# Gated cross-attention and a mixture of experts on one core: when the last three quads are routed

## The chip, the cores and the metric

The kernel runs on one core of a Trainium2 chip. A core has a matrix engine (TensorE, PE in the profile, its weight loads PEld), three engines for element-wise work (VectorE, DVE; ScalarE, ACT; GpSimd, POOL) and SyncE (SP), which issues transfers. Each engine runs its own instruction stream strictly in order, and streams meet by semaphores: an instruction can wait until a counter has reached a value. The metric is the device time of one execution, in microseconds.

## The reference, cut to what matters

8192 tokens (128 sequences of 64) of width 128 go through a gated cross-attention block of 16 heads and then a gated feed-forward block with eight experts, of which each token uses the best two.

```python
x = x + jnp.tanh(g_xattn[0]) * xattn(_layernorm(x), ctx, ctx, ...)   # 16 heads, keys masked
h = _layernorm(x)
logits = h @ router_w + router_b
topk_p, topk_i = jax.lax.top_k(softmax(logits), 2)                   # two of 8 experts
topk_p = topk_p / topk_p.sum(-1, keepdims=True)
moe = sum(combine[e] * (gelu((h @ w1[e] + b1[e]) * gate[e]) @ w2[e] + b2[e]) for e in range(8))
shared = (gelu((h @ sw1 + sb1) * sgate) @ sw2 + sb2) * sigmoid(shared_weight)
y = moe + shared
x = x + jnp.tanh(g_ffn[0]) * (layernorm(y) * ln_g + ln_b)
```

## The kernel before

The program has three stages, each in a block of its own with a barrier behind it: `attention`, `experts` and `combine`. The barrier is line 190: every engine finishes its stream (a DRAIN record), and the next block begins when all have.

The attention works on 64 tiles of 128 tokens. Four tiles are a quad; there are NQ = 16 quads. All engines run over the same list of tile steps n, each written as (q, u) with n = 4q + u. In step n TensorE makes the scores of tile n, transposes the probabilities of tile n-1, multiplies the values of tile n-2 and projects tile n-3; VectorE takes the maxima of tile n, the reciprocal of the sums (`rsum`) and the product `aT` of tile n-2, and adds tile n-3 to `x_all` (line 592); ScalarE does the exponential of tile n-1 and copies its transposes (`PT`, line 881) and the transposed maxima (`mT`, line 948), which TensorE's `subtract` (line 409) needs. The list goes on for sixteen steps after the last scores (n = 63), for the rest of the pipeline.

Into these steps the routing of a finished quad is woven, in this chain:

- normalisation: 14 small steps on VectorE, each of which needs the one before (`norms`, lines 610 to 641), for the mean and inverse deviation of a quad, and in the same instructions for another quad's first normalisation
- `xn2` on ScalarE (line 926), four instructions. Two buffers alternate by quad, so `xn2` of quad q waits until the scatters of quad q-2, which read the same buffer, have landed (`scattered`)
- four transposes on TensorE (line 484), the copy `x2T` (line 955), the logits (line 490), `LT` (line 958) with a store of `x2T`, one transpose back (line 472)
- `copy_logits` and twelve choice steps on VectorE (`route_a`, lines 651 to 683), again a chain
- `prefix` on TensorE (lines 450 and 454), which counts tokens ahead, `positions` (690, 694) and `route_b` (699 to 724) on VectorE, whose end, `slots`, says where each row goes
- eight scatters on POOL (line 179), which send 128 rows each to the experts' lists in DRAM. A group of them waits for `slots` (`rb_step`) and for the values of tile n-2 (`att_done`).

What runs in which step is written out in the code: the tables `FIRST` and `THEN` weave normalisation and choice of two quads between the attention's instructions (the word `place` numbers the gaps between these in a step), and the `if u == ...` lines do the rest. Quad q is normalised in (q+1, 3) and (q+2, 0), its logits are made in (q+2, 1) to (q+2, 3), it is chosen in (q+2, 3) and (q+3, 0), placed in (q+3, 1), and its scatters go three, three and two in (q+3, 2), (q+3, 3) and (q+4, 0). The eight of the last quad stand in the experts' block, ahead of everything else there on POOL.

`prepare` (lines 761 to 772) multiplies the shared expert's and the experts' weights with gates, six VectorE instructions; it stands in (16, 1). In the experts' block all engines wait for the lists: SP waits for every scatter (line 1101) before it loads the first rows.

Of the kernel before, what the change touches and what calls it, by code (L numbers as in the profile page):

```python
# [26 lines left out]
P = 128  # L27
# [155 lines left out]
def attention(nc, a, NT, lists, m):  # L183
# [6 lines left out]
    with ExitStack() as ctx:  # L190
# [102 lines left out]

        LOADS = 2
# [72 lines left out]
        def _(pe):  # L367
# [89 lines left out]

            def feed_a(u, par, q):

                if u == 1 and exists(q + 1, NQ):  # L460
                    need(pe, xn_ready, q + 1, per=QT, total=NQ)
                    need(pe, kT_ready, q + 1, total=NQ)
                    for t in range(QT):
                        i = pe.transpose(f_ps[:, t * P:(t + 1) * P], xn[:, t * P:(t + 1) * P], ident)
                    i.then_inc(xT_done, 1)
                if u == 2 and exists(q + 1, NQ):
                    need(pe, xT_ready, q + 1, total=NQ)
                    need(pe, x2T_ready, q - 2, total=NQ)
                    pe.matmul(f_ps[:, :], wq, xT[:, :], start=True, stop=True).then_inc(q_done, 1)
                if u == 3 and exists(q - 2, NQ):  # L470
                    need(pe, LT_ready, q - 2, total=NQ)
                    pe.transpose(f_ps[:, 0:P], LT[:, :], ident).then_inc(lgT_done, 1)

            def feed_b(u, j, par, q):
                if u == 0 and exists(q + 1, NQ):
                    p2 = quad_loaded(pe, j, par, 1)
                    need(pe, v_ready, q, per=4, total=NQ)
                    pe.matmul(f_ps[:, :], wk, cT[:, p2, :], start=True, stop=True).then_inc(k_done, 1)
                if u == 1 and exists(q - 2, NQ):
                    need(pe, xn2_ready, q - 2, per=QT, total=NQ)  # L480
                    need(pe, xT_ready, q + 1, total=NQ)
                    need(pe, lg_copied, q - 3, total=NQ)
                    for t in range(QT):
                        i = pe.transpose(f_ps[:, t * P:(t + 1) * P], xn2[:, par, t, 0:D], ident)
                    i.then_inc(x2T_done, 1)
                if u == 2 and exists(q - 2, NQ):
                    need(pe, x2T_ready, q - 2, total=NQ)
                    need(pe, q_ready, q + 1, per=2, total=NQ)
                    for t in range(QT):
                        i = pe.matmul(f_ps[32 * t:32 * t + 32, 0:P], rw,  # L490
                                      x2T[:, par, t * P:(t + 1) * P], start=True, stop=True)
                    i.then_inc(lg_done, 1)
                if u == 3 and exists(q + 1, NQ):
                    need(pe, q_ready, q + 1, per=2, total=NQ)
                    need(pe, lg_copied, q - 2, total=NQ)
                    for t in range(QT):
                        i = pe.matmul(f_ps[:, t * P:(t + 1) * P], cT[:, 1 - par, t * P:(t + 1) * P], wv,
                                      start=True, stop=True)
                    i.then_inc(v_done, 1)

            def step(j):
                for v in range(2 * QT):
                    par, u = v // QT, v % QT
                    q = j * 2 + par
                    n = j * 2 * QT + v
                    if u == 1 and exists(q - 3, NQ):
                        need(pe, aT_ready, n - 3)
                        need(pe, x2_ready, n - 4)
                        prefix(q - 3)
                    if exists(n - 3, NT):  # L510
                        project_out(n - 3, (u - 3) % QT)
                    if exists(n, NT):
                        scores(n, u, par, q)
                    feed_a(u, par, q)
                    if exists(n - 2, NT):
                        if u == 2:
                            need(pe, v_ready, q, per=4, total=NQ)
                        if u == 1 and exists(q - 3, NQ):
                            need(pe, pref_copied, q - 3, per=2, total=NQ)
# [14 lines left out]
        def _(ve):  # L534
# [239 lines left out]
            def norms_and_routes(*which):  # L774
                def run(j, par, q, at):
                    for kind, i in which:
                        if kind == "n" and q + at <= NQ + 1:
                            norms(i, q + at, (par + at) % 2)
                        if kind == "r" and exists(q + at - 3, NQ):
# [14 lines left out]

            def between(place, j, u, par, q):
                if u == 0:
# [8 lines left out]
                elif u == 1:  # L805
                    if exists(q - 3, NQ):
                        if place == 0:
                            positions(0, q - 3)
                            positions(1, q - 3)
                        elif place == 1:  # L810
                            route_b(0, q - 3, 1 - par)
                        elif place >= 3 and place != 6:
                            route_b({3: 1, 4: 2, 5: 3, 7: 4}[place], q - 3, 1 - par)
                        if place == 7:
                            route_b(5, q - 3, 1 - par)
# [12 lines left out]
                else:  # L828
                    if place == 1 and exists(q + 1, NQ):
                        add_bias(q + 1)  # L830
                    if place == 4 and exists(q - 2, NQ):
# [4 lines left out]
            def step(j):  # L836
                for v in range(2 * QT):
# [26 lines left out]
                    if (q, u) == (NQ, 1):  # L864
# [7 lines left out]
        def _(ac):  # L872
# [18 lines left out]

            def spread_keys(q, p2, which):
# [6 lines left out]
            def step(j):  # L899
                for v in range(2 * QT):  # L900
# [7 lines left out]
                    if u == 1 and exists(q - 3, NQ):  # L908
                        need(ac, ra_step, q - 3, per=RA_STEPS, total=NQ)
# [12 lines left out]
                    if u == 1 and exists(q - 2, NQ):  # L922
# [29 lines left out]
                    if u == 1 and exists(q - 2, NQ):  # L952
# [3 lines left out]
                    if u == 2 and exists(q - 2, NQ):  # L956
                        need(ac, lg_done, q - 2, total=NQ)
                        ac.activation(LT[:, :], f_ps[:, 0:P], ACT.Identity, bias=rb).then_inc(LT_ready, 1)
                        ac.dma_start(xn2T[:, cols_of((q - 2) * QT, QT)], x2T[:, par, :]).then_inc(x2T_kept[par], 16)
# [8 lines left out]
        def _(po):  # L968
# [23 lines left out]
            def step(j):  # L992
                for v in range(2 * QT):
# [632 lines left out]
```

## Time and profile before

| | us |
|---|---|
| median of 3 runs | 808.53 (806.44 to 810.66) |
| the profiled execution | 808.09 |
| its span in the trace | 806.3 |
| attention up to the last scores | 0 to 411.5 |
| from there to the experts' first instruction | 411.5 to 444.5 |
| experts' start, until the first rows are there | 444.5 to 469 |
| experts' loop | 469 to 717 |
| combine | 717 to 806.3 |

The page's busy shares are PE 86%, DVE 77%, ACT 65% and POOL 35% of the span. Stages with different limits stand behind these means, so the stretches above are read one by one: a timeline gives start, duration, engine, line and operation of each instruction, and in brackets the idle time of the engine before it and what ended it. In the trace's names buffer numbers are left out, so `xn` stands for `xn` and `xn2`, and `pair` for any of the accumulators.

### The profile page before, as it was taken

To read this page: it belongs to the slowest core of one execution; us is meant where nothing else is said; L and a number is where in the kernel's file an instruction comes from. 1 tells how busy PE (TensorE), PEld (TensorE's weight loads), DVE (VectorE), ACT (ScalarE), POOL (GpSimd) and SP (SyncE) were. 2 spreads that over 40 slices of the span, in tenths; PEclk is the share of its full clock that TensorE was granted. 3 is DMA by queue.
4 is the path that set the end of the run, shared out by engine and by line. 5 is a ranking of instruction groups with operands and counts; after the bars stand their busy time and mean duration, and the time that the engine had idled before them with its cause. 6 is when DMAs were issued, how large, how long until landed. Compare 5 with 4: busy or idle time off the path is not lost. (4 is left out here: it accounts for less than half of the span.)

```text
span 806.3 us, 25062 instructions
## 1 busy us (share of the span) xinstructions
PE 693.5 (86%) x8074; PEld 540.2 (67%) x8075; DVE 621.0 (77%) x2328; ACT 522.8 (65%) x1117; POOL 280.0 (35%) x293
## 2 busy tenths in 40 slices
PE   1799999999999999979971798999999999968830
PEld 0366666666666666646650488999999999945520
DVE  5488898898988889858884758766666666629998
ACT  1487888778878787757741355666666666628873
POOL 5000013333233233312356425555665555520000
PEclk9999999999999999989995699999999999979975
DMA  4111012222212222320112932222222222244652
GB/s 127 39 41 40 21 60 59 80 81 81 62 48 75 61 81 81 85 75 23 41 45 76 242 97 66 70 77 79 77 77 79 75 74 76 76 116 137 174 146 83
DMA packets 74960, 64.59 MB, mean 80 GB/s; under 512 B 8320, under 2 KB 62848, under 8 KB 74624
## 3 DMA queue, kind: packets, MB, share of 16 engines
q1 hardware_dynamic: 53360, 32.96, 15.8%
q0 software_dynamic: 8448, 17.45, 6.8%
q10 hardware_dynamic: 13072, 13.12, 5.2%
q8 instruction: 49, 0.80, 0.4%
q14 instruction: 31, 0.25, 0.1%
HBM read 36.22 MB, written 23.09 MB: 74 GB/s over the span
## 5 line engine op out<-in xcount | busy, mean ns | idle before, releaser
L179 POOL DMA_INDIRECT expert_lists<-xn,slots x128 | 127.4, 996 | 313.7 <-PE pair L438 279.5
L1235 ACT ACTIVATE hT<-pair,b1g_c,gate_c 128x256 f32<-128x256 f32 x272 | 138.5, 563 | 92.7 <-PE pair L79 92.7
L1360 POOL DMA_INDIRECT expert_results<-y,dest x136 | 141.4, 1040 | 117.3 <-DVE y L1337 96.3
L1174 PE MATMUL pair<-w,hT 128*128 x1088 | 132.6, 275 | 0.0
L1174 PEld LDWEIGHTS pair<-w,hT 128*128 128x128 f32 x1088 | 126.8, 192 | 0.0
L881 ACT ACTIVATE PT<-pair 128x512 f32<-128x512 f32 x128 | 75.5, 590 | 28.3 <-PE pair L422 27.8
L565 DVE TENSOR_REDUCE mx<-pair 128x16 f32<-128x1024 f32 x64 | 77.9, 1217 | 17.3 <-PE pair L392 15.8
L77 PE MATMUL pair<-rT,w_now 128*128 128x256 f32 x276 | 83.6, 303 | 3.1 <-DVE rT L71 3.0
L1308 DVE CAST w_now<-w 128x1024 fp32r x71 | 50.7, 714 | 37.4 <-issue 37.4
L79 PE MATMUL pair<-rT,w_now 128*128 128x256 f32 x276 | 78.1, 283 | 0.0
L78 PE MATMUL pair<-rT,w_now 128*128 128x256 f32 x276 | 78.0, 283 | 0.0
L907 ACT ACTIVATE prob<-pair 128x1024 f32<-128x1024 f32 x64 | 65.6, 1025 | 18.3 <-PE pair L409 17.7
L387 PE MATMUL pair<-kbd,qg 64*64 64x256 f32 x1024 | 72.7, 401 | 0.0
L422 PE MATMUL pair<-cst,prob 128*128 128x128 f32 x512 | 69.9, 279 | 0.0
L581 DVE RECIPROCAL rsum<-pair 128x128 f32<-128x128 f32 x64 | 60.8, 950 | 1.1 <-PE pair L438 1.1
L422 PEld LDWEIGHTS pair<-cst,prob 128*128 128x128 f32 x512 | 54.9, 141 | 5.8
L77 PEld LDWEIGHTS pair<-rT,w_now 128*128 128x128 f32 x276 | 52.6, 191 | 4.7 <-issue 4.2
L78 PEld LDWEIGHTS pair<-rT,w_now 128*128 128x128 f32 x276 | 52.9, 192 | 0.0
L69 DVE CAST rT<-pair 128x256 fp32r<-128x256 f32 x70 | 29.7, 424 | 30.1 <-PE pair L1152 30.0
L79 PEld LDWEIGHTS pair<-rT,w_now 128*128 128x128 f32 x276 | 52.7, 191 | 0.0
L592 DVE SCALAR_TENSOR_TENSOR x_all<-pair,gates,x_all 128x128 f32<-128x128 f32 x64 | 22.4, 351 | 37.4 <-PE pair L446 37.4
L392 PE MATMUL pair<-key_r,mask_hl 128*128 128x512 f32 x128 | 48.3, 459 | 0.0
(182 smaller groups left out, 1421.1 us busy)
## 6 DMA issues: line engine op xcount, KB each, us to landing
rows<-expert_lists SPq DMA_DIRECT2D x70, 130.0 KB, 2.2
yin<-expert_results SPq DMA_DIRECT2D x16, 512.0 KB, 5.5
x_all<-in_x SPq DMA_DIRECT2D x16, 256.0 KB
cT<-in_ctx_T SPq DMA_DIRECT2D x16, 256.0 KB, 3.2
pad_k<-in_mask_BxS_ik SPq DMA_DIRECT2D x16, 256.0 KB, 4.3
xn2T<-x2T ACTq DMA_DIRECT2D x16, 256.0 KB, 2.3
w<-in_w ACTq DMA_DIRECT2D x4, 1024.0 KB, 12.0
out<-res ACTq DMA_DIRECT2D x7, 512.0 KB, 4.8
```

The costliest lines, as they stand in the source:

```text
L77: pe.matmul(out, ah, bh, start=True, stop=False)
L78: pe.matmul(out, ah, bl, start=False, stop=False)
L79: return pe.matmul(out, al, bh, start=False, stop=True)
L179: po.indirect_dma_start(lists[:, :], bass.IndirectOffsetOnAxis(ap=m.slots[:, par, t, k:k + 1], axis=0), m.xn2[:, par, t, :], None).then_in ...
L387: pe.matmul(ps[S * b:S * b + S, at:at + 256], qg[rows, par, s, u * P + S * b:u * P + S * b + S], kbd[rows, par, 2 * u + b].rearrange("p j ...
L422: t = pe.transpose(pt_ps[h][:, i * P:(i + 1) * P], prob[:, u % 2, p * P:(p + 1) * P], ident)
L565: ve.tensor_reduce(mx[:, u % 2, :], sc_ps[u % 2][:, :].rearrange("p (h k) -> p h k", k=S), X, ALU.max, negate=True).then_inc(maxed, 1)
L881: ac.activation(PT[:, u % 2, h * 512:(h + 1) * 512], pt_ps[h][:, :], ACT.Copy).then_inc(PT_ready, 1)
L907: ac.activation(prob[:, (u - 1) % 2, :], sc_ps[(u - 1) % 2][:, :], ACT.Exp).then_inc(exped, 1)
L1174: last = pe.matmul(y_ps[par][:, h * D:(h + 1) * D], hT[:, par, c, h * P:(h + 1) * P], w2[:, bass.ds(e, 1), c, :].rearrange("p a d -> p (a ...
L1235: ac.activation(hT[:, par, c, :], h_ps[par][c // 2][:, (c % 2) * SL:(c % 2 + 1) * SL], ACT.Gelu, bias=b1g_c[:, c, bass.ds(e, 1)], scale=ga ...
L1360: po.indirect_dma_start(results[:, :], bass.IndirectOffsetOnAxis(ap=dest[:, par, h, :], axis=0), y[:, par, h, :], None).then_inc(sent[par] ...
```

## The change

A quad is now either paced (0 to 12, as before) or hurried (13, 14 and 15). For a hurried quad q all 14 normalisation steps stand in (q+1, 3), `xn2` and the transposes in (q+2, 0), logits and the transpose back in (q+2, 1), the copy and all twelve choice steps in (q+2, 2), `prefix`, `positions` and all of `route_b` in (q+2, 3), and the scatters three, three and two in (q+3, 0), (q+3, 1) and (q+3, 2). Quads 11 and 12 send their scatters four and four in (q+3, 2) and (q+3, 3). `prepare` moves from (16, 1) to (15, 1). No instruction is added or dropped.

```diff
+        LATE = NQ - 3
+        def paced(q):
+            return 0 <= q < LATE
+        def hurried(q):
+            return LATE <= q < NQ
...
-                if u == 3 and exists(q - 2, NQ):
-                    need(pe, LT_ready, q - 2, total=NQ)
-                    pe.transpose(f_ps[:, 0:P], LT[:, :], ident).then_inc(lgT_done, 1)
+                if u == 3 and paced(q - 2):
+                    turn_logits(q - 2)
+                if u == 1 and hurried(q - 2):
+                    route_logits(q - 2, par)
...
+                if u == 0 and hurried(q - 2):
+                    need(pe, v_ready, q, per=4, total=NQ)
+                    turn_rows(q - 2, par)
...
+                if u == 1 and hurried(q - 2):
+                    turn_logits(q - 2)
...
-                    if u == 1 and exists(q - 3, NQ):
+                    counted = q - 3 if u == 1 and paced(q - 3) else q - 2 if u == 3 and hurried(q - 2) else None
+                    if counted is not None:
                         need(pe, aT_ready, n - 3)
                         need(pe, x2_ready, n - 4)
-                        prefix(q - 3)
+                        prefix(counted)
...
+            LATE_NORMS = {2: (1,), 3: (2, 3), 4: (4,), 5: (5, 6, 7, 8), 7: (9, 10, 11, 12, 13, 14)}
+            LATE_ROUTES = {1: (1, 2), 2: (3, 4), 3: (5, 6), 4: (7,), 5: (8, 9, 10, 11, 12)}
...
             def between(place, j, u, par, q):
+                if u == 2 and hurried(q - 2):
+                    if place == 0:
+                        copy_logits(q - 2)
+                    for i in LATE_ROUTES.get(place, ()):
+                        route_a(i, q - 2)
+                if u == 3 and hurried(q - 2):
+                    place_and_weigh(place, q - 2, par)
+                if u == 3 and hurried(q - 1):
+                    for i in LATE_NORMS.get(place, ()):
+                        norms(i, q + 1, 1 - par)
...
-                    if (q, u) == (NQ, 1):
+                    if (q, u) == (NQ - 1, 1):
                         prepare()
...
-                    if u == 1 and exists(q - 2, NQ):
+                    late = hurried(q - 2)
+                    if u == (0 if late else 1) and exists(q - 2, NQ):
                         need(ac, ln_step, q + 2, per=LN_STEPS, total=NQ + 4)
                         need(ac, scattered[par], j - 2, per=16 * 2 * QT, total=NQ // 2)
...
+                    if u == 1 and late:
+                        logits_out(q - 2, par)
...
-                    if u == 2 and exists(q - 3, NQ - 1):
-                        scatter(n, q - 3, 1 - par, range(0, 3))
-                    if u == 3 and exists(q - 3, NQ - 1):
-                        scatter(n, q - 3, 1 - par, range(3, 6))
-                    if u == 0 and exists(q - 4, NQ - 1):
+                    if u == 2 and paced(q - 3):
+                        scatter(n, q - 3, 1 - par, range(0, 3) if q - 3 < LATE - 2 else range(0, 4))
+                    if u == 3 and paced(q - 3):
+                        scatter(n, q - 3, 1 - par, range(3, 6) if q - 3 < LATE - 2 else range(4, 8))
+                    if u == 0 and 0 <= q - 4 < LATE - 2:
                         scatter(n, q - 4, par, range(6, 8))
+                    if u <= 2 and hurried(q - 3) and q - 3 < NQ - 1:
+                        scatter(n, q - 3, 1 - par, (range(0, 3), range(3, 6), range(6, 8))[u])
```

`place_and_weigh` holds the calls of `positions` and `route_b` as they stood in `between`, and `turn_rows`, `route_logits`, `turn_logits` and `logits_out` the lines of the same work on TensorE and ScalarE.

On ScalarE, steps (15, 0) and (15, 1), from behind the first of the copies of `v` (`vb`). Before:

```order
L919 ACTIVATE vb<-pair3 64x4x8x8 x3
L881 ACTIVATE PT<-pair2 128x512 [waits turned]
L948 ACTIVATE mT<-pair1 96x128 [waits subbed,max_turned]
L881 ACTIVATE PT<-pair2 128x512 [waits turned]
L907 ACTIVATE prob<-pair0 128x1024 [waits turned,subbed]
L910 ACTIVATE r_m<-r_m 128x4 [waits ra_step]
L926 ACTIVATE xn2<-x_all,ln_s,ln_r 128x128 [waits scattered1,ln_step]
L926 ACTIVATE xn2<-x_all,ln_s,ln_r 128x128 x3
L881 ACTIVATE PT<-pair2 128x512 [waits turned]
L948 ACTIVATE mT<-pair0 96x128 [waits subbed,max_turned]
L881 ACTIVATE PT<-pair2 128x512 [waits turned]
```

In the changed kernel:

```order
L966 ACTIVATE vb<-pair3 64x4x8x8 x3
L974 ACTIVATE xn2<-x_all,ln_s,ln_r 128x128 [waits scattered1,ln_step]
L974 ACTIVATE xn2<-x_all,ln_s,ln_r 128x128 x3
L922 ACTIVATE PT<-pair2 128x512 [waits turned]
L998 ACTIVATE mT<-pair1 96x128 [waits subbed,max_turned]
L922 ACTIVATE PT<-pair2 128x512 [waits turned]
L1005 ACTIVATE x2T<-pair3 128x512 [waits x2T_kept1,x2T_done]
L953 ACTIVATE prob<-pair0 128x1024 [waits turned,subbed]
L957 ACTIVATE r_m<-r_m 128x4 [waits ra_step]
L935 ACTIVATE LT<-pair3,router 128x128 [waits lg_done]
L936 DMA xn2T<-x2T 128x512
```

The four `xn2` of quad 13 and the copy `x2T` stand one step earlier, `xn2` ahead of the copies `PT` and `mT` of step (15, 0); `LT` and the store of quad 13 stand in step (15, 1) instead of (15, 2).

On VectorE, from the end of step (15, 1) into step (15, 2). Before:

```order
L723 COPY weight<-r_m 128x4 [waits rb_step]
L724 TENSOR_TENSOR weight<-r_m 128x4
L592 SCALAR_TENSOR_TENSOR x_all<-pair3,gates,x_all 128x128 [waits xb_ready,wo_done]
L597 BN_STATS st2<-x_all 128x6 [waits x2_ready]
L565 TENSOR_REDUCE mx<-pair0 128x16 [waits subbed,masked]
L570 CAST mx_hl<-mx 128x2x16 [waits maxed]
L575 TENSOR_TENSOR mx_hl<-mx,mx_hl 128x2x16 [waits max_split]
L581 RECIPROCAL rsum<-pair3 128x128 [waits aT_ready,att_done]
L586 TENSOR_TENSOR aT<-pair3,rsum 128x128 [waits wo_done,recips]
```

In the changed kernel, from the fifth of the six instructions of `prepare` on:

```order
L794 TENSOR_TENSOR b1g_c<-b1g_c,gate_c 128x32
L796 TENSOR_TENSOR b2_row<-b2_row,sb2_row 128x1024 [waits prepared]
L617 SCALAR_TENSOR_TENSOR x_all<-pair3,gates,x_all 128x128 [waits xb_ready,wo_done]
L673 COPY lg<-pair3 128x32 [waits ra_step,lgT_done]
L622 BN_STATS st2<-x_all 128x6 [waits x2_ready]
L682 TENSOR_REDUCE r_m<-lg 128x4 [waits lg_copied]
L686 TENSOR_TENSOR ra<-lg,r_m 128x32 [waits ra_step]
L688 SCALAR_TENSOR_TENSOR ra<-ra,cst 128x32 [waits ra_step]
L690 TENSOR_REDUCE r_m<-ra 128x4 [waits ra_step]
L590 TENSOR_REDUCE mx<-pair0 128x16 [waits subbed,masked]
L692 TENSOR_TENSOR oh<-cst,r_m 128x32 [waits ra_step]
L694 SCALAR_TENSOR_TENSOR ra<-oh,ra 128x32 [waits ra_step]
```

`prepare` stands between the weights of quad 12 and the addition to `x_all`, and the copy `lg` and the choice steps of quad 13 (`r_m`, `ra`, `oh`) stand between the attention's instructions; eight of the twelve follow the maxima `mx`, all ahead of the next `rsum`.

## Rows read from the trace of the kernel before

**Rows 1.** Stage table: us, busy time of PE, PEld, DVE, ACT, POOL, PEclk, DMA share.

```profile
411.50:444.50 33.00, 10.24 (x169) 7.10 (x169) 18.49 (x123) 7.82 (x18) 19.88 (x20) 0.62 0.18 59
444.50:469.00 24.50, 19.98 (x82) 13.39 (x82) 15.71 (x41) 9.53 (x13) 8.79 (x8) 0.75 0.93 249
```

**Rows 2.** Records of the barrier line: durations in ns, starts in us.

```profile
L190 POOLq DRAIN  x1: 7367/7367/7367, 436.9 to 436.9; - x1
L190 DVEq DRAIN  x1: 316/316/316, 441.8 to 441.8; - x1
```

**Rows 3.** Timeline of POOL: start, us, instruction, idle before and releaser.

```profile
383.05 0.96 POOL L179 DMA_INDIRECT expert_lists<-xn,slots  x1 [10.39 <-PE pair L438]
...
385.58 1.19 POOL L179 DMA_INDIRECT expert_lists<-xn,slots  x1 [0.30 <-issue]
...
395.09 0.96 POOL L179 DMA_INDIRECT expert_lists<-xn,slots  x1 [0.30 <-issue]
...
410.27 0.96 POOL L179 DMA_INDIRECT expert_lists<-xn,slots  x1 [1.75 <-PE pair L438]
...
420.06 1.03 POOL L179 DMA_INDIRECT expert_lists<-xn,slots  x1 [3.20 <-DVE slots L720]
...
433.82 0.97 POOL L179 DMA_INDIRECT expert_lists<-xn,slots  x1 [2.01 <-issue]
...
441.41 0.96 POOL L179 DMA_INDIRECT expert_lists<-xn,slots  x1 [0.30 <-issue]
```

**Rows 4.** Timeline of PE, end of the attention.

```profile
396.06 1.09 PE L387 MATMUL pair<-kbd,qg 64*64 64x256 f32 x16
...
406.58 1.09 PE L387 MATMUL pair<-kbd,qg 64*64 64x256 f32 x16
...
408.83 0.63 PE L438 MATMUL pair<-PT,vb 128*32 128x64 f32 x32
...
419.97 1.12 PE L484 MATMUL pair<-cst,xn 128*128 128x128 f32 x4 [1.61 <-ACT xn L926]
```

**Rows 5.** Timeline of ACT, end of the attention and seam.

```profile
394.18 0.27 ACT L948 ACTIVATE mT<-pair 96x128 fp32r<-96x128 f32 x1
...
397.45 1.65 ACT L926 ACTIVATE xn<-x_all,ln_s,ln_r 128x128 f32<-128x128 f32 x4 [1.30 <-DMA expert_lists<-xn,slots]
...
432.09 1.65 ACT L926 ACTIVATE xn<-x_all,ln_s,ln_r 128x128 f32<-128x128 f32 x4 [5.40 <-DMA expert_lists<-xn,slots]
```

**Rows 6.** Waits of SP's queue, 430 to 475 us: total, times, longest.

```profile
SPq L1101 <- DMA expert_lists<-xn,slots: 15.1, 1, 15.1
```

**Rows 7.** Timeline of DVE in the seam.

```profile
419.83 0.15 DVE L764 TENSOR_TENSOR scols<-scols 128x2 f32<-128x2 f32 x1
...
421.99 0.34 DVE L592 SCALAR_TENSOR_TENSOR x_all<-pair,gates,x_all 128x128 f32<-128x128 f32 x1
...
423.73 0.19 DVE L657 TENSOR_REDUCE r_m<-lg 128x4 f32<-128x32 f32 x1
423.84 0.31 DVE L626 TENSOR_SCALAR ln_i<-ln_v 128x8 int32<-128x8 int32 x1
...
437.48 0.19 DVE L657 TENSOR_REDUCE r_m<-lg 128x4 f32<-128x32 f32 x1
437.70 0.19 DVE L661 TENSOR_TENSOR ra<-lg,r_m 128x32 f32<-128x32 f32 x1
...
444.55 0.17 DVE L1242 CAST ends<-count 128x8 int32<-128x8 f32 x1 [2.48 <-PEq L190]
```

**Rows 8.** Timeline of SP's queue, loads for `prepare`.

```profile
340.35 0.43 SPq L352 DMA_DIRECT2D b_row<-in_b  x1
```

**Rows 9.** Timeline of DVE in the last attention steps.

```profile
401.56 0.35 DVE L592 SCALAR_TENSOR_TENSOR x_all<-pair,gates,x_all 128x128 f32<-128x128 f32 x1 [0.37 <-PE pair L446]
...
404.83 0.95 DVE L581 RECIPROCAL rsum<-pair 128x128 f32<-128x128 f32 x1
```

**Rows 10.** Stage table of two microseconds, columns as in rows 1.

```profile
418.00:420.00 2.00, 0.39 (x28) 0.23 (x17) 1.68 (x10) 1.65 (x4) 0.00 (x0) 0.83 0.02 4
```

More of the change, by code:

```diff
@@ L456, in prefix, with turn_rows, route_logits, turn_logits @@
                 i.then_inc(pref_done, 1)
+            def turn_rows(q, par):
+                need(pe, xn2_ready, q, per=QT, total=NQ)
+                need(pe, lg_copied, q - 1, total=NQ)
+                for t in range(QT):
+                    i = pe.transpose(f_ps[:, t * P:(t + 1) * P], xn2[:, par, t, 0:D], ident)
+                i.then_inc(x2T_done, 1)
+            def route_logits(q, par):
+                need(pe, x2T_ready, q, total=NQ)
+                for t in range(QT):
+                    i = pe.matmul(f_ps[32 * t:32 * t + 32, 0:P], rw,
+                                  x2T[:, par, t * P:(t + 1) * P], start=True, stop=True)
+                i.then_inc(lg_done, 1)
+            def turn_logits(q):
+                need(pe, LT_ready, q, total=NQ)
+                pe.transpose(f_ps[:, 0:P], LT[:, :], ident).then_inc(lgT_done, 1)
             def feed_a(u, par, q):
@@ L478, in feed_b @@
                     pe.matmul(f_ps[:, :], wk, cT[:, p2, :], start=True, stop=True).then_inc(k_done, 1)
-                if u == 1 and exists(q - 2, NQ):
-                    need(pe, xn2_ready, q - 2, per=QT, total=NQ)
+                if u == 0 and hurried(q - 2):
+                    need(pe, v_ready, q, per=4, total=NQ)
+                    turn_rows(q - 2, par)
+                if u == 1 and paced(q - 2):
                     need(pe, xT_ready, q + 1, total=NQ)
[L482 to L487, printed above, removed]
+                    turn_rows(q - 2, par)
+                if u == 1 and hurried(q - 2):
+                    turn_logits(q - 2)
+                if u == 2 and paced(q - 2):
                     need(pe, q_ready, q + 1, per=2, total=NQ)
[L489 to L492, printed above, removed]
+                    route_logits(q - 2, par)
                 if u == 3 and exists(q + 1, NQ):
@@ L517, in step @@
                             need(pe, v_ready, q, per=4, total=NQ)
[L518 to L519 removed]
+                        if counted is not None:
+                            need(pe, pref_copied, counted, per=2, total=NQ)
                         values(n - 2, (u - 2) % QT, par if u >= 2 else 1 - par)
@@ L805, in between @@
                 elif u == 1:
[L806 to L815, printed above, removed]
+                    if paced(q - 3):
+                        place_and_weigh(place, q - 3, 1 - par)
                     if place == 2 and exists(q + 1, NQ):
@@ L830, in between @@
                         add_bias(q + 1)
-                    if place == 4 and exists(q - 2, NQ):
+                    if place == 4 and paced(q - 2):
                         copy_logits(q - 2)
@@ L890, in norm_x, with logits_out @@
                                   bias=ln_s2[:, par, t:t + 1], scale=ln_r2[:, par, t:t + 1]).then_inc(xn_ready, 1)
+            def logits_out(q, par):
+                need(ac, lg_done, q, total=NQ)
+                ac.activation(LT[:, :], f_ps[:, 0:P], ACT.Identity, bias=rb).then_inc(LT_ready, 1)
+                ac.dma_start(xn2T[:, cols_of(q * QT, QT)], x2T[:, par, :]).then_inc(x2T_kept[par], 16)
             def spread_keys(q, p2, which):
@@ L955, in step @@
                         ac.activation(x2T[:, par, :], f_ps[:, :], ACT.Copy).then_inc(x2T_ready, 1)
[L956 to L959, printed above, removed]
+                    if u == 2 and paced(q - 2):
+                        logits_out(q - 2, par)
             for j in range(J0, J1):
```

22 lines of the change are left out of this document (16 added, 6 removed).

## The prediction

> **What bounds the kernel now.** I read the stage table first. The change touches only the end of the attention and the seam behind it, so I need that seam alone: from 411.5 us, where the last scores are done, to 444.5 us, where the experts' stage begins, TensorE works 10.2 of 33.0 us, and VectorE and POOL do not fill it either [rows 1]. Something serial sets its length. Second came the records at the barrier. POOL's own drain ends at 436.9 + 7.37 = 444.3, VectorE's at 441.8 + 0.32 = 442.1 [rows 2]: POOL holds the barrier, 1.93 after its last scatter (441.41 + 0.96 = 442.37) [rows 3]. Third, POOL's timeline: a scatter every 1.265 us in a row, 0.96 busy; it starts 0.8 after the values matmuls that free it (408.83 + 0.63 = 409.46 [rows 4] to 410.27) or right behind slots, which its row at 420.06 names; quad 13's eight begin there, quad 14's end at 442.37, with one pause of 2.01 for which nothing is shown [rows 3]. Fourth, ScalarE: the second normalisation (xn2) of a quad waits until the scatters of the quad two before have landed, 1.40 after POOL's end (396.05 to 397.45), and takes 1.65; that of quad 15 begins at 432.09 [rows 5]. What follows the barrier starts at it: SP waits 15.1 us for quad 15's scatters, which are issued behind it [rows 6]. So a shift of the barrier should reach the end whole, and the question is where POOL's last scatter of quad 14 goes.
>
> I call the tile step in which the scores of tile n are made step n: 59 closes quad 14, 60 to 63 are quad 15, 64 to 71 have no scores.
>
> **The change part by part.** It adds no computation and takes none away; it moves routing forward by two steps (quad 13) and, with it, what the in-order queues have behind it.
>
> *First, what the last attention steps lose.* Step 59 gets nine more normalisation steps on VectorE, each of which needs the one before. Such a pair stands some 0.22 apart (as the choice steps do, 437.48 to 437.70) [rows 7], so VectorE is 2.0 late at its end; the next item hides this. Step 60: ScalarE gets xn2 of quad 13 ahead of the PT and mT copies. It waits for quad 11's scatters. These now go four and four: from 383.05, eight at 1.265 with one observed 0.23 longer, end at 393.1, landed 394.5; plus 1.65 is 396.1. Behind it stand PT and mT; mT, ready at 394.18 + 0.27 = 394.45 before [rows 5], comes at 396.85, and TensorE's row turn and subtract wait for it. The scores of tile 61 move from 396.06 [rows 4] to 398.0 (+2.4 for mT, less 0.4 of a wait for aT that is then over). Price 2.0.
>
> Step 61 ends on VectorE with prepare(), 419.83 to 421.99, 2.16 us [rows 7], which waits for nothing here (the last of its loads is issued at 340.35 [rows 8]), and stands ahead of the x_all addition. That moves from 401.56 [rows 9] to 405.2. Step 62 then carries the copy of the logits and all twelve choice steps, each needing the last: 0.22 apart alone (437.48 to 437.70) against 0.11 when another chain is woven in (423.73 to 423.84) [rows 7]. From 405.2: addition, copy, statistics 0.6, four choice steps 0.9, the maxima 1.14, eight choice steps with the split of the maxima between them 1.65: the reciprocal moves from 404.83 [rows 9] to 409.4, aT ends at 410.6, and with prefix and projection 0.7 the scores of tile 63 move from 406.58 [rows 4] to 411.4: +4.8.
>
> Step 63 gets positions, weights and 14 normalisation steps, some 3 us of VectorE; VectorE ends it at 418.6. That is hidden by the next wait: xn2 of quad 14 needs quad 12's scatters landed. Their last four need the values of tile 61, which end 2.8 after the scores of 63 begin (406.58 to 409.46 before [rows 4]), 414.2. Start 415.0, four scatters 4.76, landing 1.40: 421.1, xn2 done 422.75. TensorE has the row turn of quad 14 in front of the projection of tile 62 and the values of 63, so both wait: turn 0.6, copy x2T and logits 1.3, values 1.1, reciprocal and aT 1.3, projection 0.5: the last x_all addition starts at 427.7 instead of 421.99 [rows 7]: +5.7.
>
> This is at the clock of 1.00. Before, the granted clock was 0.83 in 418 to 420 us, after idle stretches of TensorE up to 1.61 [rows 4, 10], and the turn ran at 1.2 GHz (419.97: 1.12) [rows 4]. The same kind of idle stretch now stands in front of the turn of quad 14. Bounds: nothing, if 2.4 GHz still holds there, and 1.5 if turn (+0.5), logits (+0.2), values (+0.7, by the ratio of turn) and projection (+0.1) run at 1.2 GHz. I take 1.5, as the row at 419.97 has the same stretch before it: A = +7.2.
>
> *Second, what the seam gains.* From the last x_all addition (T): copy of the logits 0.6, twelve choice steps at 0.22 to oh_bf 2.4, prefix and positions 0.8, then the end of routing quad 14 woven with the normalisation of quad 15: slots at T + 6.6, normalisation done at T + 7.8. POOL starts quad 14 at T + 6.9 (0.3, as between any two of its scatters), eight scatters 9.82, drain 1.93, start 0.25 (444.3 to 444.55 [rows 2, 7]): the stage begins at T + 18.9. Before it was 444.55 - 421.99 = 22.6 behind T. So B = -3.7. VectorE's own branch is late next: xn2 of quad 15 at T + 7.9, and from there to slots and drain what it is before (432.09 to 442.1 [rows 2, 5]), T + 17.9, one below POOL's.
>
> The pause of 2.01 is a cost on both sides of nothing. Before it stood after nine scatters in a row; now the longest row is eight. I take it as gone, which is in B; if it is tied to a place in the program, it costs 2.0.
>
> The rest hides: the xn2T store on ScalarE's queue moves a step ahead with its quad and is waited for only at the seam's end; SP's queue has nothing to issue there after the loads of [rows 8]; ScalarE's exponential of the choice moves with its quad, 0.2.
>
> Sum against the profiled execution of 808.09 (span 806.3): +7.2 - 3.7 = +3.5, 811.6. The median of the runs shown is 0.44 above the profiled one: 812.0.
>
> The DVE rows above show a dependent step at twice the distance of a woven one [rows 7]. [...]
>
> **The rivals.**
> 1. *Faster: the attention's end does not move.* VectorE's added 9 us would have to fit its idle time in steps 60 to 63. For it: VectorE is not full in the seam [rows 1], and single steps idle 0.3 to 1.0 ahead of x_all (0.37 in [rows 9]). Against: that is about 4 us in all, and ScalarE's wait for the landing is no VectorE work. Price: A = 0, B stays: -3.7, 804.8. The sign turns at A = 3.7.
> 2. *The pause comes back* in quad 14's eight scatters: +5.5, 814.0. For it: same queue, same scatters; against: the shorter row.
> 3. *The clock falls earlier.* With idle stretches of 0.4 to 1.0 in steps 60 to 63, 1.2 GHz could begin there; about 4 us of TensorE work in a step, two of them stretched by half: +4, 816.
> 4. *The chain costs no more than the weave.* 0.11 less for 12 choice steps in step 62 (-1.3), and in the seam for 12 choice and 6 to 7 normalisation steps (-2.0): +0.2, 808.7. The row pairs speak against it. [...]
> 5. *The shift is swallowed behind the barrier*, where the DMA engines are busy 0.93 of the stage [rows 1]: 0, 808.5. Against: the weights' loads are issued behind the barrier too.
>
> **How the numbers follow.** 0.5% is 4.0 us, about what a measurement here can tell from no change: below 804.5 counts as faster, above 812.6 as slower. Forecast 0.52, with its own range 809.5 to 814 (clock bound -1.5, landing and latencies 1 to 2 either way), 0.30 of it below 812.6 and 0.22 above. Rival 1 0.12 (0.10 faster, 0.02 same), rival 2 0.16 and rival 3 0.06 slower, rivals 4 and 5 0.07 each, same. Faster 0.10, same 0.46, slower 0.44. The range 805 to 816 takes in the rivals' values but for the tail of the first and of the third.
>
> **What would show it.** In the changed profile: xn2 of quad 13 right behind the v copies on ScalarE with a wait on the scatter DMA of about 2 us, and the scores of tile 61 2 us later than now; prepare between weight and x_all of step 61 and the scores of tile 63 4 to 6 later; the last x_all addition near 429; POOL's drain the last at the barrier, near 447.8; everything behind it shifted as a block. The forecast is wrong in its first half if the scores of tile 63 begin before 410, and in its second if barrier minus last x_all addition is not near 18.9 (21 with the pause), or if VectorE's drain ends after POOL's.

## The result, and the profile after

| | kernel before | changed kernel |
|---|---|---|
| median of ten runs beside each other | 808.81 us (806.44 to 811.67) | 816.94 us (813.98 to 820.40) |
| ratio to before, 95% interval | 1 | 1.0101 (1.0079 to 1.0123) |
| profiled execution, span | 808.09, 806.3 | 817.54, 815.7 |
| mean granted clock of TensorE | 0.946 | 0.942 |

The change costs 8.1 us. The forecast had 3.5 of them, and 816.94 lies just outside its range of 805 to 816.

The stage table of the changed kernel, columns as in [rows 1], for the same two stretches, which now begin 8.3 and 8.6 us later:

```profile
419.80:453.10 33.30, 11.70 (x160) 8.64 (x159) 16.06 (x94) 7.62 (x17) 18.06 (x19) 0.55 0.17 57
453.10:478.00 24.90, 18.78 (x82) 12.51 (x82) 15.64 (x41) 9.56 (x13) 8.79 (x8) 0.84 0.91 244
```

The stretch is no shorter than before, 33.3 us. It says that something came late, not what. TensorE's timeline (start, us, instruction, idle before and releaser): the scores of tiles 60, 61 and 63, the turn of tile 63 and the row turn of quad 14.

```profile
392.80 1.09 PE L395 MATMUL pair<-kbd,qg 64*64 64x256 f32 x16
...
400.22 1.99 PE L395 MATMUL pair<-kbd,qg 64*64 64x256 f32 x16
...
414.81 1.09 PE L395 MATMUL pair<-kbd,qg 64*64 64x256 f32 x16
...
423.46 1.97 PE L430 MATMUL pair<-cst,prob 128*128 128x128 f32 x8
...
427.65 1.09 PE L470 MATMUL pair<-cst,xn 128*128 128x128 f32 x4 [2.22 <-issue]
```

The scores of tile 61 take 1.99 in place of 1.09 [rows 4], and those of tile 63 begin 8.2 us later than before. The granted clock in that place, two microseconds each (the third number from the end):

```profile
398.00:400.00 2.00, 1.82 (x19) 1.38 (x19) 0.15 (x1) 2.00 (x5) 0.00 (x0) 0.87 0.00 0
400.00:402.00 2.00, 2.00 (x18) 0.80 (x16) 1.00 (x6) 0.73 (x2) 0.00 (x0) 0.50 0.04 8
402.00:404.00 2.00, 2.00 (x46) 1.37 (x46) 0.76 (x1) 0.37 (x1) 0.00 (x0) 0.78 0.00 0
```

0.50 is 1.2 GHz: the clock falls in step 61, in which it was 2.4 GHz before (1.00 from 396 to 402 us). ScalarE's timeline shows the waits ahead of it, the second normalisation of quads 13, 14 and 15 (compare [rows 5]):

```profile
396.33 1.65 ACT L974 ACTIVATE xn<-x_all,ln_s,ln_r 128x128 f32<-128x128 f32 x4 [2.02 <-DMA expert_lists<-xn,slots]
398.49 0.26 ACT L998 ACTIVATE mT<-pair 96x128 fp32r<-96x128 f32 x1
...
425.90 1.65 ACT L974 ACTIVATE xn<-x_all,ln_s,ln_r 128x128 f32<-128x128 f32 x4 [5.00 <-DMA expert_lists<-xn,slots]
441.98 1.65 ACT L974 ACTIVATE xn<-x_all,ln_s,ln_r 128x128 f32<-128x128 f32 x4 [4.46 <-DVE ln_s L663]
```

Two waits for a landing stand there, 2.02 and 5.00, with `mT` behind the first. Quad 15 no longer waits for one. VectorE: `prepare`, the x_all addition that it holds up, the last x_all addition and the first instruction of the experts' stage [rows 7, 9]:

```profile
406.49 0.15 DVE L789 TENSOR_TENSOR scols<-scols 128x2 f32<-128x2 f32 x1
408.64 0.34 DVE L617 SCALAR_TENSOR_TENSOR x_all<-pair,gates,x_all 128x128 f32<-128x128 f32 x1
...
434.02 0.35 DVE L617 SCALAR_TENSOR_TENSOR x_all<-pair,gates,x_all 128x128 f32<-128x128 f32 x1 [0.89 <-PE pair L454]
...
453.10 0.17 DVE L1292 CAST ends<-count 128x8 int32<-128x8 f32 x1 [1.11 <-PEq L190]
```

From the last x_all addition to the experts' stage it is now 19.08 us, 22.56 before. POOL's timeline [rows 3] (the last scatter of quad 12, the first two and the last of quad 14), then the two drains at the barrier [rows 2] and SP's wait behind it [rows 6]:

```profile
422.19 0.96 POOL L179 DMA_INDIRECT expert_lists<-xn,slots  x1 [0.30 <-issue]
...
440.95 0.96 POOL L179 DMA_INDIRECT expert_lists<-xn,slots  x1 [2.35 <-DVE slots L745]
442.53 0.97 POOL L179 DMA_INDIRECT expert_lists<-xn,slots  x1 [0.62 <-issue]
...
450.11 0.96 POOL L179 DMA_INDIRECT expert_lists<-xn,slots  x1 [0.30 <-issue]
```

```profile
L190 POOLq DRAIN  x1: 7211/7211/7211, 445.6 to 445.6; - x1
L190 DVEq DRAIN  x1: 318/318/318, 451.7 to 451.7; - x1
```

```profile
SPq L1151 <- DMA expert_lists<-xn,slots: 15.9, 1, 15.9
```

POOL is last at the barrier as before (452.8 against VectorE's 452.0), the gap between quad 14's first two scatters is 0.62 in place of 2.01, and behind the barrier everything is some 9 us late as a block (first rows of the experts turned at 468.25 before, 477.27 now).

Cut at the starts of the scores, the last x_all addition and the experts' stage, the profiled executions compare thus (us; the last two columns are runs told below):

| stretch | before | after | extra | forecast | own buffers | buffers, prepare late, TensorE busy |
|---|---|---|---|---|---|---|
| scores 59 to 60 | 5.68 | 6.58 | +0.90 | 0 | 6.56 | 6.56 |
| 60 to 61 | 5.82 | 7.42 | +1.60 | +2.0 | 6.10 | 6.10 |
| 61 to 62 | 5.39 | 6.61 | +1.22 | 0 | 5.39 | 5.39 |
| 62 to 63 | 5.13 | 7.98 | +2.85 | +2.8 | 7.99 | 6.64 |
| 63 to last x_all | 15.41 | 19.21 | +3.80 | +2.4 | 15.73 | 14.59 |
| last x_all to experts | 22.56 | 19.08 | -3.48 | -3.7 | 19.27 | 19.28 |
| sum | 59.99 | 66.88 | +6.89 | +3.5 | 61.04 | 58.56 |

The scores of tile 59 already begin 1.66 later in the profiled execution of after (384.56, 386.22). That is no part of the change: over the runs below they begin anywhere from 382.3 to 386.3, in kernels of either order.

### The profile page after: what moved, and what is told of

Its sections match the earlier page's. It is cut to its first block and busy times, and to the rows that moved or that the text cites. A ratio compares the mean times of both kernels' runs of the same rounds, so it can differ in the third digit from the quotient of the medians.

```text
span 815.7 us, 25057 instructions
## 1 busy us (share of the span) xinstructions
PE 696.0 (85%) x8074; PEld 543.4 (67%) x8075; DVE 623.5 (76%) x2328; ACT 522.2 (64%) x1117; POOL 278.8 (34%) x293
```

## Experiments

Each ratio is to runs of the kernel before on the same chip. The theory from the comparison: the loss is the two landing waits of ScalarE with what follows from them (TensorE idle, the clock falls), and the chain on VectorE in step 62; the seam does what was forecast. The rivals: prepare alone, the clock alone, or one wait alone.

**prepare back to (16, 1).**

```diff
-                    if (q, u) == (NQ - 1, 1):
+                    if (q, u) == (NQ, 1):
                         prepare()
```

> The changed kernel with prepare back in step (16, 1). Theory: the loss is one chain through the last attention steps, in which each in-order block ahead of attention work adds to the next; prepare then gives back what it holds up there: the x_all addition of step (15, 2) moves forward by 1.7 us (from behind prepare at 408.64 to behind the projection, 406.9), and everything behind it too: 815 to 815.5, 1.5 to 2 us under the changed kernel. In (16, 1) prepare lies in an idle stretch of VectorE of 4.3 us. Rival: the seam (POOL's scatters, landings) sets the end, whatever VectorE does in steps 61 and 62: no change, 817. Second rival: prepare only hides a wait that TensorE has anyway after the clock fell in step 61: 0 to -0.5.

Measured: 818.64 us, ratio 1.0109 (1.0086 to 1.0133): no gain, so the theory missed. Step 62 is shorter (6.65 in place of 7.98), but the last addition comes no earlier. One part of this is that prepare now stands in front of it, as VectorE's timeline shows; another is that the scores of tile 63 took 1.63 in place of 1.09 in this execution, and quad 12's last scatters began 5.14 behind their start in place of 3.59:

```profile
432.06 0.15 DVE L789 TENSOR_TENSOR scols<-scols 128x2 f32<-128x2 f32 x1
...
434.38 0.34 DVE L617 SCALAR_TENSOR_TENSOR x_all<-pair,gates,x_all 128x128 f32<-128x128 f32 x1
```

**A buffer of its own for each of quads 13, 14 and 15.** `xn2` and `slots` have two buffers, even and odd quads; here the last three quads get a third, fourth and fifth, and `xn2` waits for no landing there.

```diff
-    m.xn2 = sb("xn2", [P, 2, QT, ROW])
+    m.xn2 = sb("xn2", [P, 5, QT, ROW])
+def held(q, NQ):
+    return q % 2 if q < NQ - 3 else q - NQ + 5
...
-                        need(ac, scattered[par], j - 2, per=16 * 2 * QT, total=NQ // 2)
+                        if held(q - 2, NQ) < 2:
+                            need(ac, scattered[par], j - 2, per=16 * 2 * QT, total=NQ // 2)
```

> The changed kernel with buffers of their own for xn2 and slots of quads 13, 14 and 15, so that their xn2 waits for no landing. Theory: ScalarE's wait for the landing is the first and largest block: in (15, 0) it goes (2.0 us), with it TensorE's idle stretch and so the stretch at 1.2 GHz in step 61 (1.7 us); in (16, 0) xn2 of quad 14 is bound by its normalisation instead of the landing (some 4 us earlier, of which 2 to 3 reach the last addition). Sum -5.5 to -7: 810 to 811.5. Rival: VectorE's choice chain and prepare set the pace of steps 61 to 63 and would be late anyway: -2 to -3, 814 to 815.

Measured: 809.38 us, ratio 1.0001 (0.9983 to 1.0020), 8.1 us back where 5.5 to 7 were expected. The whole loss is gone as far as the interval tells; in the table 1.05 of 6.89 is left. Scores of tile 61 on TensorE, then the last x_all addition on VectorE:

```profile
398.37 1.09 PE L399 MATMUL pair<-kbd,qg 64*64 64x256 f32 x16
```

```profile
427.48 0.35 DVE L621 SCALAR_TENSOR_TENSOR x_all<-pair,gates,x_all 128x128 f32<-128x128 f32 x1 [0.58 <-PE pair L458]
```

With the wait the clock's fall in step 61 goes too (table above). The seam stays near what it was (19.27), so its gain does not come from the waits.

**Only one of the two waits taken away.** A third buffer for quad 13 alone (shown), or for quad 14 alone (with `NQ - 2` there):

```diff
+def held(q, NQ):
+    return 2 if q == NQ - 3 else q % 2
```

> The changed kernel with a third buffer of xn2 and slots that quad 13 alone uses, so that its second normalisation in (15, 0) no longer waits for the landing of quad 11's scatters; the wait of quad 14 for quad 12 in (16, 0) stays. Theory 1 (both waits cost, about half each): the 2.0 us wait in (15, 0) and the fall of the granted clock in step 61 go, the scores of tile 63 begin some 3 us earlier than in the changed kernel, and so do quad 12's last scatters and all behind them: 813 to 814 us. Theory 2 (only the second wait counts, the first is swallowed in it): 816 to 817. Theory 3 (the fall of the clock behind the first wait is the whole loss): 809 to 811.

> The changed kernel with a third buffer of xn2 and slots that quad 14 alone uses: the wait of its second normalisation in (16, 0) for the landing of quad 12's scatters goes, the wait of quad 13 for quad 11 in (15, 0) and the fall of the clock behind it stay. Theory 1 (both waits cost, about half each): the scores of tile 63 begin as late as in the changed kernel (near 413 to 415), xn2 of quad 14 then waits some 1 us for VectorE in place of 5 us for the landing: 812.5 to 814 us. Theory 2 (only the second wait counts): 809 to 810. Theory 3 (the clock behind the first wait is the whole loss): 816 to 817.

Measured: quad 13's buffer 811.13 us, ratio 1.0042 (1.0019 to 1.0064); quad 14's 812.44, 1.0053 (1.0032 to 1.0074). Against the changed kernel's 1.0101 that is 4.8 and 3.9 us back, together 8.7 where both at once give 8.1: within the intervals the waits add up, and the first theory of both holds. In the profiled executions the stretch behind step 63 is 16.91 with quad 14's buffer, 2.3 below the changed kernel. ScalarE with quad 13's buffer, where the second wait stands unchanged:

```profile
420.71 1.65 ACT L979 ACTIVATE xn<-x_all,ln_s,ln_r 128x128 f32<-128x128 f32 x4 [5.12 <-DMA expert_lists<-xn,slots]
```

and with quad 14's, where the first stands, the second has become one for VectorE, and the scores of tile 61 are again at 1.2 GHz:

```profile
395.27 1.65 ACT L979 ACTIVATE xn<-x_all,ln_s,ln_r 128x128 f32<-128x128 f32 x4 [2.85 <-DMA expert_lists<-xn,slots]
...
423.25 1.65 ACT L979 ACTIVATE xn<-x_all,ln_s,ln_r 128x128 f32<-128x128 f32 x4 [1.17 <-DVE ln_s L667]
```

```profile
399.70 1.99 PE L399 MATMUL pair<-kbd,qg 64*64 64x256 f32 x16
```

**TensorE kept busy through the first wait.** One matmul that nobody reads (shown), then two, ahead of quad 13's row turn:

```diff
                     need(pe, v_ready, q, per=4, total=NQ)
+                    if exists(q, NQ):
+                        for _ in range(1):
+                            pe.matmul(f_ps[:, :], wq, xT[:, :], start=True, stop=True)
                     turn_rows(q - 2, par)
```

> The changed kernel with one matmul more of 128x512 (1.0 us, its result is overwritten unread) in TensorE's idle stretch of 1.1 us ahead of quad 13's row turn in (15, 0). Theory: the idle stretch of 396.99 to 398.07 is what lets the granted clock fall in step 61 (0.87, 0.50, 0.78 in the three windows from 398 us); with TensorE busy there the clock stays at 1.00 and scores of step 61 take 1.7 us again instead of 2.9: -1.2 to -1.7 at the scores of tile 63 and at the end, 815.2 to 815.7. Rival: the clock falls for another cause (the state of the chip, the matmuls' kind): no change or +0.3.

> The changed kernel with two matmuls of 128x512 (1.02 us each, a result nobody reads) ahead of the row turn of quad 13 in (15, 0), so that TensorE works through the wait for the landing instead of idling. Theory (the granted clock falls in step 61 because TensorE idles there, and the fall costs 1.5 to 1.8 us beside the wait): scores of tile 61 take 1.09 + 0.73 us again instead of 1.99 + 1.06, the scores of tile 63 begin 1 to 2 us earlier: 815.5 to 816.5 us, ratio near 1.009. Rival (the clock follows something else, or what it gives back is swallowed by the next wait for quad 12's landing): clock or time as in the changed kernel, 817 to 818.

Measured: one, 818.76 us, ratio 1.0111 (1.0088 to 1.0134), no gain: the landing took 3.1 us after POOL's end in the profiled execution, TensorE still idled 1.71 and the scores of tile 61 still took 1.99. Two, 814.66, ratio 1.0084 (1.0068 to 1.0100), 1.4 us below the change's ratio; the two intervals overlap, the trace is plainer. TensorE there (the first row is the two added matmuls), and the clock beside it:

```profile
395.87 1.88 PE L510 MATMUL pair<-xT,w_att 128*128 128x512 f32 x4
398.67 0.66 PE L470 MATMUL pair<-cst,xn 128*128 128x128 f32 x4 [0.92 <-ACT xn L977]
...
400.56 1.09 PE L395 MATMUL pair<-kbd,qg 64*64 64x256 f32 x16
```

```profile
400.00:402.00 2.00, 2.00 (x31) 1.25 (x29) 1.01 (x6) 1.37 (x3) 0.00 (x0) 1.00 0.00 0
```

The wait stands, longer even (3.62), and the clock holds: the stretch from the scores of tile 61 to those of 62 is 5.38 as before, 1.2 less than in the changed kernel. So of the 4.8 us that the first wait costs, 1.2 to 1.4 are the clock. The rest is put down to the wait itself, which no run shows alone: in the five profiled kernels that have it, stretch 60 to 61 takes 7.04 to 9.33 (8.72 here), 0.9 to 3.2 above that with own buffers.

**The same parts put into the kernel before**: prepare in (15, 1), shown; the own buffers; prepare in (17, 1).

```diff
-                    if (q, u) == (NQ, 1):
+                    if (q, u) == (NQ - 1, 1):
                         prepare()
```

> The kernel before with nothing changed but prepare in (15, 1) instead of (16, 1). Theory: its 2.2 us stand ahead of the x_all addition and the maxima of step 62, where VectorE idled 0.37 and 1.00; some 1.0 to 1.8 us reach the scores of tile 63, the routing of quad 13 behind them, and POOL's sixteen scatters, which start on its slots: +1.0 to +1.8, 809.8 to 810.6. Rival: the idle time swallows it, 808.8. Rival: prepare in (16, 1) was itself in front of the path there, -0.5 to -2.

> The kernel before with a buffer of its own of xn2 and slots for each of quads 13, 14 and 15, so that no second normalisation of the last quads waits for a landing. Theory (the waits cost only where xn2 stands ahead of the copies of scores and probabilities with a short distance to the scatters, as in the changed kernel; in the kernel before they are hidden and POOL sets the barrier): 808 to 809.5 us, ratio 0.999 to 1.001. Rival (they cost the kernel before too, 1 to 2 us each): 805 to 807, and then the gain of the buffers in the changed kernel is no property of the change.

> The kernel before with prepare in step (17, 1), in VectorE's 8.75 us of idle time ahead of quad 15's logits. Theory (in the kernel before POOL's row of scatters, begun behind slots of quad 13 at 420.06, sets the barrier and not the last x_all addition): the last x_all addition moves 1 to 2 us forward, the barrier does not: 808 to 809 us, ratio 0.999 to 1.001. Rival (VectorE's path to the end of attention sets the barrier too): 806.5 to 807.5.

Measured: 810.30 us, ratio 1.0007 (0.9992 to 1.0021); 808.44, 1.0003 (0.9991 to 1.0015); 807.68, 1.0000 (0.9983 to 1.0018). The first is short of the +1.0 to +1.8 that was expected (step 62 grows by 0.59). The other two have the times that were expected, though in the third the stretch from the scores of tile 59 to the last x_all addition is only 0.45 shorter, where 1 to 2 were expected. POOL in the third of these kernels, the first and the tenth scatter of its row:

```profile
418.69 0.96 POOL L179 DMA_INDIRECT expert_lists<-xn,slots  x1 [3.39 <-DVE slots L720]
...
431.64 0.97 POOL L179 DMA_INDIRECT expert_lists<-xn,slots  x1 [1.88 <-issue]
```

In the kernel before, 2 us of VectorE's work in (15, 1) or (16, 1) or a landing wait cost nothing that these intervals show: POOL's row, begun behind slots of quad 13, sets the barrier. The gain of the buffers belongs to the change.

**Only quads 14 and 15 hurried**, with own buffers and prepare in (16, 1):

```diff
-        LATE = NQ - 3
+        LATE = NQ - 2
```

> Only quads 14 and 15 are hurried, each with a buffer of its own; quad 13 is routed at the old pace and prepare stands in (16, 1) again. So steps 60 to 63 lose only the normalisation of quad 14, while the seam keeps its gain. Theory (the loss of the attention's end is a sum of what was put into steps 60 to 63, the seam's gain of 3.5 us depends on quad 14 alone): last x_all addition 1 to 3 us later than in the kernel before, seam 19: 806 to 808 us, below both kernels. Rival 1 (quad 13 must be early, else POOL's row for quads 13 and 14 runs together and sets the barrier as before): 809 to 811. Rival 2 (any routing ahead of the last projections costs what the seam gains): 809.

Measured: 809.96 us, ratio 1.0024 (1.0005 to 1.0042). The theory missed; the first rival's time came. From the scores of tile 59 to the last x_all addition it takes 40.8 us where before has 37.4, 0.4 more than expected at most, and the seam is 22.2 again. POOL's timeline, quad 13's first scatter, quad 14's first and second:

```profile
421.19 1.02 POOL L183 DMA_INDIRECT expert_lists<-xn,slots  x1 [8.38 <-DVE slots L749]
...
431.91 0.96 POOL L183 DMA_INDIRECT expert_lists<-xn,slots  x1 [0.30 <-issue]
434.79 0.97 POOL L183 DMA_INDIRECT expert_lists<-xn,slots  x1 [1.92 <-issue]
```

Quad 13's row runs into quad 14's, and the pause is back. The seam's gain needs quad 13 early: that takes its row off POOL's path to the barrier.

**Own buffers with prepare in (16, 1), then in (17, 1), then with TensorE kept busy.** In (17, 1) VectorE idled 5.2 us. The third kernel adds three matmuls that nobody reads, ahead of prefix of quad 13, the projection of tile 61 and the values of tile 62.

```diff
+            def busy(cols):
+                pe.matmul(f_ps[:, 0:cols], wq, xT[:, 0:cols], start=True, stop=True)
...
+                        if u == 3:
+                            need(pe, lg_copied, counted, total=NQ)
+                            if exists(n, NT):
+                                busy(512)
                         need(pe, aT_ready, n - 3)
```

> The changed kernel with a buffer of its own for each of quads 13, 14 and 15 (no wait for a landing in the last quads), and prepare in step (16, 1) again instead of (15, 1). Theory: prepare only changes its place; the scores of tile 63 begin 1.8 us earlier than with it in (15, 1), and the last x_all addition, in front of which prepare then stands with its 2.2 us, is where it was: 809 to 810 us, the same as with the buffers alone. Rival: in (16, 1) it falls into a time in which VectorE waits for TensorE anyway, and 1.8 us are gained: 807.5.

> The changed kernel with a buffer of its own for each of quads 13, 14 and 15, and prepare in step (17, 1), behind the last normalisation steps of quad 15, where VectorE idles 5.2 us in the run with the buffers alone (435.4 to 440.6). Theory (with the landing waits gone, prepare's 2.16 us stand on VectorE's path both in (15, 1) and in (16, 1), and cost nothing in (17, 1)): last x_all addition near 425.5 against 427.5 with the buffers alone, seam 19.1 unchanged, 806.5 to 807.5 us, a ratio near 0.998. Rival 1 (the steps behind wait for TensorE or ScalarE anyway): as with the buffers alone, 808.5 to 809.5. Rival 2 (an earlier end closes the gaps in POOL's row, so that the pause returns): 809 to 810.

> The changed kernel with a buffer of its own for each of quads 13, 14 and 15 and prepare in (17, 1), and with three matmuls that nobody reads where TensorE idles about 1 us for VectorE's chain: 128x512 ahead of prefix of quad 13 in (15, 3), 128x384 ahead of the projection of tile 61 and 128x512 ahead of the values of tile 62 in (16, 0). Theory (what is left of the loss at the attention's end is partly the clock at 1.2 GHz, which the idle of 1 us ahead of the scores of tile 63 brings on): scores of tile 63 take 1.09 + 0.73 us in place of 1.99 + 1.22, the turn in (16, 0) 1.09 in place of 1.97, the last x_all addition comes 1.5 to 2.5 us earlier than without them: 804 to 805.5 us, ratio 0.996 to 0.997. Rival 1 (the clock falls a step later all the same): 806 to 807, ratio 0.998 to 0.9995. Rival 2 (VectorE's chain, not TensorE, sets the pace of these steps, and the matmuls stand in front of it): 806.5 to 808.

Measured: 807.62 us, ratio 0.9996 (0.9975 to 1.0017); 806.53, 0.9988 (0.9972 to 1.0004); 806.13, 0.9968 (0.9946 to 0.9990). The first is no different from the buffers alone, as its theory has it: step 62 is 1.34 shorter, the stretch behind step 63, in which prepare now stands, 2.14 longer. In the second, step 62 is 1.26 shorter, but the scores of tile 63 take 1.99 (1.72 with the buffers alone) and the stretch behind their start is 1.10 longer. The third is below the kernel before by 0.3%, with 1 just outside its interval; its three matmuls were not tried one by one. Scores of tile 63 on TensorE without and with the matmuls:

```profile
407.56 0.19 PE L462 MATMUL pair<-oh_bf,tri_bf 128*128 128x32 bf16 x1 [1.09 <-DVE aT L615]
...
408.33 1.99 PE L399 MATMUL pair<-kbd,qg 64*64 64x256 f32 x16
```

```profile
405.85 1.13 PE L471 MATMUL pair<-xT,w_att 128*128 128x512 f32 x2
407.01 0.19 PE L462 MATMUL pair<-oh_bf,tri_bf 128*128 128x32 bf16 x1
...
407.69 1.09 PE L399 MATMUL pair<-kbd,qg 64*64 64x256 f32 x16
```

The idle stretch of 1.09 goes, and in this execution the clock holds; from the scores of 63 to the last addition it is 14.59 in place of 16.83. That the idle stretch makes the clock fall is less sure here than in step 61, as the changed kernel held the clock behind one of 1.06 in this place.

## Why the prediction was wrong

The bound was read rightly: POOL's last scatter of quad 14 sets the barrier, and a shift of the barrier reaches the end whole. The second half (B) held: seam 19.08 against 18.9, POOL's drain last, the pause gone but for 0.32, of which a shorter drain (1.74 in place of 1.93) makes up a part. The rivals by which the attention's end does not move, the pause comes back, or the shift is swallowed behind the barrier are out.

The step that failed is the size of A, the attention's end: 10.4 measured (the first five rows of the table) where 7.2 stood. Term by term:

- *Step 59, forecast 0, measured +0.90.* The nine added normalisation steps on VectorE were called hidden. Part of them was not: TensorE's projection waits 0.60 for `aT` there. Every kernel here with three hurried quads has this stretch at 6.6 us.
- *Step 60, forecast +2.0, measured +1.60.* The mechanism was right. With own buffers 0.28 of it stay, with `xn2` still ahead of `mT` on ScalarE, so the wait itself is 1.32.
- *Step 61, forecast 0, measured +1.22.* The clock fell. This was the third rival's mechanism, which had a chance of 0.06 and a price of 4: it came, at a third of that price. The idle stretch of step 60 was in the forecast's own sum; what it does to the clock was charged only behind quad 14's wait, where the trace of before had an example [rows 10].
- *Step 62, forecast +2.8, measured +2.85.* Right in the sum. prepare is some 1.3 of it (7.98 to 6.73 without) where the forecast had 1.6, the rest is put down to the dependent chain, 1.6 where it had 1.2. The fourth rival, by which the chain costs no more than the weave, would have had 1.5 in all; the choice steps stand 0.22 to 0.23 apart there (409.43, 409.66, 409.89).
- *Behind step 63, forecast +2.4, measured +3.80.* Quad 12's landing took 2.75 us after POOL's end (422.19 + 0.96 to 425.90), not 1.40. That is 1.35 of the 1.40 missing. The term for the clock came true: from the end of `xn2` (427.55) to the last addition it took 6.47, where 6.45 was forecast.

The landing is where the profile had more to say than was read from it. The prediction took 1.40 from the one row nearest in time. The trace of before has longer ones, that of quad 2's scatters for instance (POOL's last one, then the normalisation of quad 4 on ScalarE, which waits for them):

```profile
175.17 0.96 POOL L179 DMA_INDIRECT expert_lists<-xn,slots  x1 [0.30 <-issue]
```

```profile
179.13 1.65 ACT L926 ACTIVATE xn<-x_all,ln_s,ln_r 128x128 f32<-128x128 f32 x4 [2.47 <-DMA expert_lists<-xn,slots]
```

That landing took 179.13 - 176.13 = 3.00. The Trainium skill ("DMA: Bandwidth & Descriptors", Anatomy of one DMA — SWDGE (gpsimd) path) puts a fixed cost of about 2 us on a transfer, most of it the receipt of the write in the target memory. The traces agree in size and show a spread, 1.4 to 3.2 us.

At the two places that matter the spread goes with the order. Quad 11's landing was 1.39 to 1.49 in the four profiled kernels that send its scatters in threes and wait for it, and 1.52 to 3.17 in the five that send them four and four; quad 12's was 1.41 to 1.69 in three and 2.51 to 3.07 in five. So the grouping in fours, whose effect on the landing the forecast took as nothing, may lengthen it. No run changes the grouping alone, and scatters in threes land as late elsewhere (the 3.00 above), so this stays open.

The change cost 8.1 us where 3.5 were forecast. Of the 4.6 missing, terms of A make 3.2 and the seam 0.2. The remaining 1.2 have no place at the attention's end: in the profiled executions they lie in landing waits earlier in the attention, which differ from execution to execution, and behind the barrier, where SP's wait is 15.9 in place of 15.1. The wait for quad 11 may be another part, as its landing of 1.57 in the profiled execution is near the lower end of the 1.52 to 3.17 above. This stays open.

## What to carry to other kernels

Work moved ahead in an in-order queue takes its waits with it: ask how far the new place is from what it waits for, and price the wait by the spread of the rows of that kind in the trace, not by one of them. A buffer more for the moved items can be worth more than the move: here it took two landing waits away and gave the loss back. And where a wait makes TensorE idle, charge the clock in the step behind it as well; here matmuls put into the wait held it.

## What the runs showed of the hardware

- The landing of scatters after POOL's end varies from 1.39 to 3.2 us, also at one and the same place (quad 11's: 1.39 to 3.17 over nine kernels); one place near 348 us stands apart, with 6.1 to 7.6 in every trace. Quad 12's was 2.5 to 3.1 in all five profiled kernels that hurry quad 13 and wait for it, and 1.41 to 1.69 in three of the old order; what makes it longer was not found.
- The pause on POOL is tied to a place, between the first and the second scatter of quad 14: 1.88 to 2.01 in the kernels in which the scatters ahead of it form an unbroken row, 0.62 to 0.63 where POOL had waited for slots of quad 14. Its cause stays open.
- In step 60 the granted clock fell to 1.2 GHz behind idle stretches of TensorE of 1.08 us (the changed kernel) and 1.91 us (quad 14's buffer alone), and held behind one of 0.92 after 1.88 us of matmuls. An idle of about 1.1 us ahead of the scores of tile 63 did either: the clock fell behind 1.09 with prepare in (17, 1) and behind 1.06 with quad 14's buffer alone, and held behind 1.06 in the changed kernel and with quad 13's buffer alone. So the length of the idle stretch alone does not settle it.
